# One scale for both quantiser norms, a shared RMS multiplication, and a new order of steps

### What does this kernel compute?

```python
h = h + _L1_ffn_ref(_layernorm(h, axis=-1), ...)      # the layer norm has eps 1e-5

def rmsnorm(x, g):
    return x * lax.rsqrt(mean(x * x, -1) + 1e-6) * g
def activation_quant(x):
    scale = 127.0 / maximum(max(abs(x), -1), 1e-5)
    return clip(round(x * scale), -128, 127) / scale
def bitlinear(x, w, g):
    return activation_quant(rmsnorm(x, g)) @ weight_quant(w).T
up, gate = split(bitlinear(x, w_in, g_in), 2)         # 192 -> 2 x 512
return bitlinear(silu(gate) * up, w_out, g_out)       # 512 -> 192
```

### Which lines change?

The mean over a row of the normalised squares follows from the variance v of the row: with R the product of both root factors, R = 1/sqrt(v (1 + 1e-6) + 1e-11). The rows are no longer multiplied by it. Only the mean is subtracted, in the same VectorE instruction that multiplies by the weight, and the peak is taken of these rows. The factors 1/127 and 1e-5 are folded into one constant, so that the quantising step is max(peak/127, LEAST), with LEAST = (1e-5/127)/R, and its reciprocal is the row's factor. For the product that scales the output, the step is multiplied by RINV (which holds R over 1e-5/127) and by a weight constant. The second norm is done likewise. Steps `minus4`, `coef4`, `norm4`, `floor4`, `floor5` and `coef5` are gone; `var4`, `step4`, `step5` (VectorE) and `rinv5` (GpSimd) are new; `round4` and `round5` wait for the reciprocals instead of `scale4` and `scale5`. The multiplication of y by the second weight goes to VectorE for tiles 2 to 6 of group 1, and stays with GpSimd for the other nine tiles. All positions in `AT` are new; for instance `back00` begins at place 1018 and not 1263.

```diff
+Q_STEP = Q_EPS / 127.0
+GAINED = [(1, j) for j in range(2, J)]
+def gain(g, j):
+    return "dgain5" if (g, j) in GAINED else "gain5"
...
-    steps += [(name, g, p) for name in ("h3", "stats4", "aggr4", "minus4", "coef4", "norm4", "rinv4", "gain4", "peak4", "floor4", "rcp4", "scale4",
+    steps += [(name, g, p) for name in ("h3", "stats4", "aggr4", "var4", "rinv4", "gain4", "peak4", "step4", "rcp4", "scale4",
...
-        steps += [(name, g, j) for name in ("fi", "sgl", "y2", "square", "gain5", "peak5")]
-    return steps + [(name, g, p) for name in ("coef5", "floor5", "rcp5", "scale5", "round5", "q2", "q2t", "q2turn", "out", "o", "store")]
+        steps += [(name, g, j) for name in ("fi", "sgl", "y2", "square", gain(g, j), "peak5")]
+    return steps + [(name, g, p) for name in ("rinv5", "step5", "rcp5", "scale5", "round5", "q2", "q2t", "q2turn", "out", "o", "store")]
...
 ScalarE, round4 and round5
-                    act.wait_ge(*done("scale4", g, p))
+                    act.wait_ge(*done("rcp4", g, p))
...
-                    act.wait_ge(*done("scale5", g, p))
+                    act.wait_ge(*done("rcp5", g, p))
...
 VectorE
+                elif name == "var4":
+                    dve.wait_ge(*done("aggr4", g, p))
+                    dve.tensor_scalar(pair(VAR, p, small_b), aggr_b[:, slice(*PAIRS[p]), 1], (1.0 + RMS_EPS) * Q_STEP ** 2, RMS_EPS * LN_EPS * Q_STEP ** 2,
+                                      ALU.mult, ALU.add).then_inc(sems[name], 1)
                 elif name == "gain4":
-                    dve.wait_ge(*done("norm4", g, p))
-                    dve.tensor_tensor(xb[:, a:b], xb[:, a:b], gin[:].unsqueeze(1).to_broadcast([TT, b - a, D]), ALU.mult).then_inc(sems[name], 1)
+                    dve.wait_ge(*done("aggr4", g, p))
+                    for j in range(*PAIRS[p]):
+                        ins = dve.scalar_tensor_tensor(xb[:, j, :], h[:, g, j, :], aggr_b[:, j, 0:1], gin[:], ALU.subtract, ALU.mult)
+                    ins.then_inc(sems[name], 1)
+                elif name in ("step4", "step5"):
+                    dve.wait_ge(*(done("peak4", g, p) if name == "step4" else done("peak5", g, PAIRS[p][1] - 1)))
+                    dve.wait_ge(*done(f"rinv{name[4]}", g, p))
+                    dve.scalar_tensor_tensor(pair(peak, p, small_b), pair(peak, p, small_b), 1.0 / 127.0, pair(LEAST if name == "step4" else STEP, p, small_b),
+                                             ALU.mult, ALU.max).then_inc(sems[name], 1)
+                elif name == "dgain5":
+                    dve.wait_ge(*done("square", g, j))
+                    dve.tensor_tensor(y2[:, j, :], y2[:, j, :], gout[:], ALU.mult).then_inc(sems[name], 1)
...
 GpSimd
                 elif name == "rinv4":
-                    pool.wait_ge(*done("coef4", g, p))
-                    then(pool.tensor_tensor(t2, rstd, rstd, ALU.mult))
-                    then(pool.tensor_tensor(t2, t2, aggr_b[:, slice(*PAIRS[p]), 1], ALU.mult))
-                    then(pool.tensor_scalar(t2, t2, RMS_EPS, None, ALU.add))
-                    pool.tensor_tensor(pair(RINV, p, small_b), t2, nhalf[:, slice(*PAIRS[p])], ALU.pow).then_inc(sems[name], 1)
+                    pool.wait_ge(*done("var4", g, p))
+                    then(pool.tensor_tensor(pair(RINV, p, small_b), pair(VAR, p, small_b), nhalf[:, slice(*PAIRS[p])], ALU.pow))
+                    pool.tensor_tensor(pair(LEAST, p, small_b), pair(VAR, p, small_b), pair(RINV, p, small_b), ALU.mult).then_inc(sems[name], 1)
-                elif name in ("floor4", "floor5"):
-                    then(pool.tensor_tensor(peak, peak, rinv, ALU.mult))
-                    then(pool.tensor_scalar(peak, peak, Q_EPS, None, ALU.max))
-                    pool.tensor_scalar(scale, peak, 1.0 / 127.0, wsc[0:TT, i:i + 1], ALU.mult, ALU.mult).then_inc(sems[name], 1)
                 elif name in ("scale4", "scale5"):
-                    pool.wait_ge(*done("rcp4" if first else "rcp5", g, p))
-                    then(pool.tensor_tensor(t2, t1, rinv, ALU.mult))
-                    pool.tensor_scalar(scale, t2, 127.0, None, ALU.mult).then_inc(sems[name], 1)
+                    pool.wait_ge(*done("step4" if first else "step5", g, p))
+                    then(pool.tensor_tensor(scale, step, rinv, ALU.mult))
+                    pool.tensor_scalar(scale, scale, wsc[0:TT, i:i + 1], None, ALU.mult).then_inc(sems[name], 1)
-                elif name == "coef5":
-                    then(pool.tensor_scalar(t2, pair(SS, p, small_b), 1.0 / FH, RMS_EPS, ALU.mult, ALU.add))
-                    pool.tensor_tensor(pair(RINV2, p, small_b), t2, nhalf[:, slice(*PAIRS[p])], ALU.pow).then_inc(sems[name], 1)
+                elif name == "rinv5":
+                    then(pool.tensor_scalar(mean, pair(SS, p, small_b), Q_STEP ** 2 / FH, RMS_EPS * Q_STEP ** 2, ALU.mult, ALU.add))
+                    then(pool.tensor_tensor(rinv, mean, nhalf[:, slice(*PAIRS[p])], ALU.pow))
+                    pool.tensor_tensor(pair(STEP, p, small_b), mean, rinv, ALU.mult).then_inc(sems[name], 1)
```

More of the change, by code:

```diff
@@ new lines @@
+    quant=[155, 195, 233, 240, 91, 108, 113, 126, 127, 129, 156, 161, 175, 178, 186, 192],
+    spread=[271, 276, 272, 280, 279, 290, 287, 293],
+    front00=[1, 4, 9, 18, 20, 26, 39, 43, 54, 64, 68, 120, 136, 144, 146, 147, 149, 150, 152, 153, 157, 160, 167, 168, 177, 171, 183, 172, 184, 188, 191, 197, 199, 202, 203, 213, 219, 223, 231],
+    back00=[1018, 1049, 1059, 1079, 1107, 1117, 1124, 1125, 1174, 1180, 1243, 1287, 1286, 1311, 1360, 1395, 1509, 1516, 1524, 1558, 1582, 1661, 1530, 1587, 1596, 1626, 1673, 1691, 1649, 1757, 1766, 1858, 1807, 1846, 1859, 1882, 1891, 1973, 2089],
@@ new lines @@
+    front01=[15, 65, 71, 78, 93, 95, 101, 102, 112, 121, 139, 145, 148, 154, 158, 159, 163, 165, 174, 179, 181, 187, 189, 193, 201, 196, 207, 198, 208, 211, 212, 214, 216, 221, 224, 225, 228, 230, 232],
+    back01=[1097, 1121, 1154, 1202, 1253, 1291, 1303, 1278, 1300, 1338, 1342, 1444, 1381, 1391, 1430, 1433, 1602, 1643, 1667, 1685, 1700, 1781, 1676, 1683, 1703, 1715, 1759, 1845, 1744, 1905, 1929, 1983, 1949, 1955, 1971, 1988, 2019, 2080, 2096],
+    front02=[107, 143, 151, 164, 166, 170, 180, 182, 200, 205, 215, 217, 226, 249, 258, 260, 261, 263, 267, 285, 312, 321, 331, 355, 378, 363, 380, 367, 381, 385, 399, 422, 433, 449, 456, 478, 485, 497, 505],
@@ new lines @@
+    back02=[1276, 1306, 1307, 1322, 1378, 1405, 1427, 1521, 1537, 1559, 1566, 1668, 1634, 1665, 1681, 1709, 1711, 1731, 1741, 1780, 1798, 1958, 1761, 1786, 1825, 1843, 1874, 1961, 1894, 1963, 1972, 2007, 1977, 1986, 2006, 2011, 2049, 2091, 2097],
+    front03=[141, 162, 176, 185, 190, 194, 204, 206, 210, 227, 245, 254, 259, 268, 269, 278, 289, 306, 356, 361, 383, 407, 410, 423, 425, 430, 427, 435, 452, 460, 467, 470, 490, 495, 507, 519, 520],
+    back03=[1335, 1354, 1409, 1519, 1592, 1601, 1595, 1615, 1645, 1737, 1815, 1760, 1787, 1841, 1877, 1892, 1907, 1912, 1936, 1964, 1979, 1978, 1984, 1991, 2063, 1997, 2015, 2027, 2032, 2051, 2100, 2104],
@@ new lines @@
+    front13=[643, 865, 878, 908, 926, 963, 971, 987, 1005, 1058, 1067, 1073, 1091, 1104, 1110, 1141, 1153, 1166, 1176, 1181, 1197, 1204, 1211, 1228, 1221, 1238, 1225, 1241, 1249, 1282, 1293, 1301, 1343, 1351, 1357, 1370, 1374],
+    back13=[1987, 1993, 1996, 2002, 2012, 2021, 2005, 2013, 2023, 2030, 2057, 2033, 2040, 2044, 2048, 2061, 2068, 2069, 2073, 2082, 2086, 2075, 2088, 2095, 2112, 2098, 2103, 2106, 2108, 2111, 2113, 2115],
+    mixer0=[235, 241, 242, 247, 236, 243, 244, 250, 237, 246, 248, 251, 255, 264, 275, 265, 273, 277, 283, 454, 459],
@@ new lines @@
+    rows0=[291, 295, 302, 317, 348, 360, 398],
+    gate0=[252, 253, 296, 343, 476, 541],
+    scan00=[281, 282, 262, 3, 284, 286, 298, 299, 307, 316, 266, 5, 294, 292, 304, 309, 318, 322, 270, 6, 297, 303, 308, 315, 324, 332, 24, 310, 301, 314, 327, 330, 337, 115, 313, 311, 319, 328, 341, 365, 138, 323, 320, 325, 339, 347, 368, 329, 335, 336, 345, 354, 369, 333, 338, 342, 351, 358, 372, 334, 340, 344, 357, 364, 376, 346, 349, 350, 362, 374, 384, 353, 366, 371, 388, 389, 390, 359, 370, 373, 394, 396, 405, 375, 377, 386, 400, 401, 415, 392, 382, 403, 409, 414, 436, 397, 387, 408, 420, 429, 444, 402, 393, 412, 428, 432, 446, 453, 538],
@@ new lines @@
+    mixer1=[524, 526, 535, 543, 551, 559, 570, 578, 566, 568, 572, 587, 601, 603, 608, 615, 632, 661, 720, 732, 798, 899, 905, 910],
+    rows1=[646, 660, 729, 746, 751, 754, 757, 810],
+    gate1=[939, 943, 941, 955, 962, 993],
```

(85 more changed lines are left out.)

71 lines of the change are left out of this document (27 added, 44 removed).

### Where does the old version spend its time?

The page is one execution under the profiler, slowest core; times in us unless marked ns, Lnnn a source line. Parts: engine busy times, 40 slices in busy tenths (PEclk is TensorE's granted clock), DMA queues, the critical chain, the costliest instruction groups (busy, mean ns, idle before and its releaser), DMA issues.

```text
span 494.2 us, 6971 instructions; the slowest of 8 cores (487.9 to 494.2 us)
## 1 busy us (share of the span) xinstructions
PE 421.7 (85%) x1949; PEld 293.4 (59%) x1949; DVE 385.6 (78%) x703; ACT 354.7 (72%) x817; POOL 329.8 (67%) x499
## 2 busy tenths in 40 slices
PE   2799999999999999999999999985666778768455
PEld 2698999876686666777565766541323335434325
DVE  0215540554889999999999999999999999977754
ACT  0234616447999889977999986695748899967664
POOL 0000021202788768999959899998678999999883
PEclk9889999999999999999999999998798989978955
DMA  7995101005940006960009910002393000000001
GB/s 213 214 187 145 58 4 55 1 0 150 277 157 1 0 1 128 196 156 0 2 5 264 268 67 1 0 2 59 112 169 110 1 1 0 1 15 15 21 0 51
DMA packets 17976, 38.39 MB, mean 78 GB/s; under 512 B 3617, under 2 KB 13505, under 8 KB 17842
## 3 DMA queue, kind: packets, MB, share of 16 engines
q1 hardware_dynamic: 16210, 37.73, 30.0%
q10 hardware_dynamic: 1728, 0.21, 0.6%
HBM read 36.53 MB, written 1.40 MB: 77 GB/s over the span
## 4 chain that ended last, share of the span: by engine, by line
PE 34%; DVE 21%; POOL 18%; issue 11%; ACT 11%; DMA 4%; SPq 1%; DVEq 0%; POOLq 0%; ACTq 0%
PE bank L714 10%; DVE ssm_mem L1149 8%; POOL ssm_mem L1293 6%; DVE ssm_mem L1137 4%; DMA front_mem<-in_xt 4%; ACT bank L914 3%; PE bank L661 3%; DVE ssm_mem L1117 3%; PE bank L651 3%; PE bank L604 2%; POOL front_mem L1329 2%; PE bank L680 2%; DVE front_mem L1172 2%; PE bank L576 2%; ACT L914 2%
## 5 line engine op out<-in xcount | busy, mean ns | idle before, releaser
L1293 POOL TENSOR_TENSOR ssm_mem<-ssm_mem 128x448 f32<-128x448 f32 (+1 forms) x192 | 178.5, 948 | 23.8 <-ACT ssm_mem L927 14.3
L714 PE MATMUL bank<-ssm_mem,ident 128*128 128x448 f32 (+1 forms) x384 | 162.5, 535 | 30.3 <-POOL ssm_mem L1293 22.0
L1149 DVE TENSOR_TENSOR_SCAN ssm_mem<-bank,ssm_mem 128x452 f32<-128x452 f32 (+1 forms) x192 | 180.0, 965 | 3.9 <-ACT bank L914 1.6
L714 PEld LDWEIGHTS bank<-ssm_mem,ident 128*128 128x128 f32 x384 | 67.5, 198 | 91.1 <-POOL ssm_mem L1293 60.6
L914 ACT ACTIVATE bank<-ssm_mem,amat 128x448 f32<-128x448 f32 (+1 forms) x192 | 108.1, 578 | 15.1 <-DVE ssm_mem L1149 13.4
L1137 DVE TENSOR_TENSOR ssm_mem<-bank,ssm_mem 128x448 f32<-128x448 f32 (+1 forms) x156 | 82.4, 549 | 3.4 <-PE bank L714 3.3
L1237 POOL TENSOR_TENSOR small<-small,nhalf 112x2 f32<-112x2 f32 (+1 forms) x24 | 16.4, 685 | 49.2 <-ACT small L840 49.2
L1282 POOL TENSOR_TENSOR ssm_mem<-ssm_mem 128x448 f32<-128x448 f32 (+1 forms) x36 | 36.6, 1017 | 12.9 <-PE bank L714 7.7
L680 PE MATMUL bank<-xT,winp 96*128 96x448 f32 (+1 forms) x96 | 36.9, 513 | 2.0 <-ACT ssm_mem L866 1.4
L914 ACT ACT_TABLE_LOAD x28 | 35.9, 1283 | 0.7 <-DVE ssm_mem L1149 0.2
L651 PE MATMUL bank<-xT,wfi 96*128 96x224 f32 (+1 forms) x192 | 35.4, 334 | 0.7 <-ACT ssm_mem L886 0.5
(11 more groups left out here) (158 smaller groups left out, 714.5 us busy)
## 6 DMA issues: line engine op xcount, KB each, us to landing
ssm_mem<-rows_scratch SPq DMA_DIRECT2D x15, 896.0 KB, 10.2
ssm_mem<-rows_scratch SPq DMA_DIRECT2D x16, 672.0 KB, 6.1
front_mem<-in_xt SPq DMA_DIRECT2D x6, 672.0 KB, 12.9
out_tiles<-h SPq DMA_DIRECT2D x6, 168.0 KB, 2.1
ssm_mem<-in_q_in SPq DMA_DIRECT2D x1, 768.0 KB, 17.9
front_mem<-in_xt SPq DMA_DIRECT2D x2, 336.0 KB, 5.0
ssm_mem<-in_x0t SPq DMA_DIRECT2D x1, 588.0 KB, 5.5
wtok<-in_w_tok SPq DMA_DIRECT2D x1, 576.0 KB, 6.4
```

The costliest lines, as they stand in the source:

```text
L714: pe.matmul(images(bank[:, YBANK, :], s), ident[:], carried(st[:, i % STBUF, :], s)[:, :, 1:], start=n == 0, stop=n == N - 1).then_inc(sem ...
L1149: dve.tensor_tensor_scan(st[:, i % STBUF, 0:n], bank[:, i % RATES, 0:n], st[:, i % STBUF, 0:n], 0.0, ALU.mult, ALU.add).then_inc(sems[name ...
L1293: pool.tensor_tensor(part, part, images(bc[:, 1, n, :], s), ALU.mult).then_inc(sems[name], 1)
```

### How long did it take before?

| | |
|---|---|
| time, median of 3 runs | 495.64 us (494.92 to 497.62) |
| span of the profiled execution, slowest core | 494.2 us |
| TensorE busy | 421.7 us, 85% |
| VectorE (DVE) busy | 385.6 us, 78% |
| ScalarE (ACT) busy | 354.7 us, 72% |
| GpSimd (POOL) busy | 329.8 us, 67% |
| chain that ended last, by engine | PE 34%, DVE 21%, POOL 18%, issue 11%, ACT 11%, DMA 4% |

### What was predicted before the run?

The prediction took VectorE and GpSimd as equally full from 400 to 430 us, and GpSimd as leading from 450 to 480 us, which sets the end. Gains of 8 us behind 450 us and 1 us before: 495.6 - 9 = 486.5 us, range 478.5 to 493.5.

### Faster or slower?

New time over old: 0.9584, so faster.

| | before | after |
|---|---|---|
| time, median | 495.28 us | 475.62 us |
| ratio to before | | 0.9584, 95% interval 0.955 to 0.9617 |
| span of the profiled execution | 494.2 us | 471.4 us |
| VectorE busy | 385.6 us | 387.9 us |
| ScalarE busy | 354.7 us | 356.2 us |

What follows compares the result with a forecast made beforehand.

Steps and rivals of the forecast that it cites:

- the shorter chain between the engines: Rounding waits for two engine crossings fewer in each norm; the last pair's closing chain of latencies shortens by about 1 us.
- Before 450 us ... I count 1 us.: Before 450 us, VectorE's added work about cancels GpSimd's relief and the earlier start of the steps; 1 us gained.
- A microsecond taken from GpSimd alone gains little there: From 400 to 430 us VectorE and GpSimd are equally full, 28.9 of 30 us each, so relieving GpSimd alone gains little.
- VectorE gains about 8 us.: VectorE's added work: five multiplications, under 4 us, and some 24 tiny steps, an estimated 4 us; about 8 us in all.
- the five multiplications of the second weight: Five multiplications moved to VectorE, each at most 0.74 us there, so under 4 us added.
- The 24 tiny steps: Some 24 tiny steps added to VectorE, an estimated 4 us.
- GpSimd loses 26 us.: GpSimd sheds about 2.5 us a pair, 20 us over eight pairs, plus 6.3 us of weight multiplications.
- the 6.3 us counted for the five multiplications: Five weight multiplications of 1.27 us each leave GpSimd, adding 6.3 us to its relief.
- Behind 450 us ... 8 us: Behind 450 us GpSimd loses 13 us, VectorE takes some 5 back, the last chain shortens about 1 us; 8 us counted.
- ScalarE loses the row normalisation and two small copies.: ScalarE sheds the row normalisation and two small copies; no size was given.
- The way to the other side: Earlier steps on full VectorE and unready steps delay TensorE and scans by 10 us; 498 us; slower by over 0.5%: 0.09.

### Why was the prediction wrong?

The forecast was 486.5 us, 9 us less than before; measured were 475.6 us, 20 us less. The direction was right, the size was not. Two steps failed: the new order was given no price of its own before the tail, and the shorter chain between the engines was priced at 1 us.

**The main cause of the outcome** is that two halves of the change, the new arithmetic and the new order of steps, pay in full only together. The new order starts the steps of the quantised layer earlier, among the scans: the first rounding of the kernel moved from 339.1 to 300.9 us, the last one of the first norm from 471.3 to 452.3 us. With that VectorE has work to the end, and its idle time after 300 us fell from 25.1 to 4.6 us. This holds only if GpSimd answers these steps soon. With the old arithmetic the same order took 512.8 us, 3.4% more than before; the new arithmetic in the old order took 491.7 us, 0.7% less; both together took 4.2% less. With idle work on GpSimd in place of the work that the arithmetic took from it, the changed kernel took 490.0 us. With two waits for GpSimd put back in the middle of VectorE's chains (the first weight's multiplication for the power, the reciprocal for the output scale), and no work added, it took 485.0 us. So GpSimd's time and the waits for GpSimd each carry a good part of the gain.

**"Before 450 us ... I count 1 us."** This step failed most: it said that up to 450 us VectorE takes up what GpSimd's relief and the earlier start of the steps give back. The last scan started 10.4 us sooner (437.2 against 447.6 us). Of these, 7.1 us were won ahead of the first scan (115.4 against 122.5 us), where the arithmetic changes next to nothing: there TensorE waited 10.4 us and not 13.9 us, and computed 115 and not 123 products of the patch embedding. With the order of the kernel before up to the first scan the changed kernel took 479.8 us, so about 1% of the time comes from the opening. The prediction took the new order as something that goes with the arithmetic and gave it no price of its own.

**"A microsecond taken from GpSimd alone gains little there", as VectorE was as full.** This was wrong. VectorE's busy time hardly changed (385.6 and 387.9 us); what fell was its idle time. GpSimd's relief let VectorE's work be placed earlier without stops, and a comparison of two busy shares does not show that. With the same order, the same chains and 20 us of idle work more on GpSimd, 14 us were lost; the stretch between the first scan and the last, where VectorE is full, grew by 7.9 us (329.7 against 321.8 us). The prediction also took VectorE as full only from 235 us; the slices of the kernel before have it full from about 148 us.

**"VectorE gains about 8 us."** Its busy time rose by 2.3 us. The lengths of its instructions add up to 430.7 us before and 437.4 us after, 6.7 us more, so the term was near in length; what it left out is that instructions overlap on the engine, and more of them after. Inside the term, the five multiplications of the second weight took 3.2 us, as forecast (under 4 us). The 24 tiny steps took 7.5 us and not 4 us: their median is 0.15 us, but one took 2.13 us and another 1.27 us. The multiplication by the first weight, which the forecast left as it was, fell from 14.9 to 11.9 us.

**"GpSimd loses 26 us."** Its busy time fell by 20.8 us, with 77 instructions fewer; the lengths of its instructions fell by 23.5 us (from 343.2 to 319.7 us). The term was somewhat too large. It took the power at 0.85 us, where the medians of the three powers of a pair are 0.69 to 0.72 us in the kernel before, and counted eight operations fewer a pair, where the code has nine (four other small ones and not three). For the 6.3 us counted for the five multiplications nothing came back: with them on GpSimd the kernel took 476.2 us, the same within the intervals.

**"Behind 450 us ... 8 us"**, made of GpSimd's 13 us, less 5 us that VectorE takes back, and about 1 us for a shorter chain of latencies in the last pair. Behind the last scan 12.4 us were won (34.2 against 46.6 us). That GpSimd leads this stretch was right: its busy time there fell from 33.6 to 21.8 us. The 1 us for the chain was the term that failed. With the two waits for GpSimd put back and GpSimd's work there as small as in the change (20.4 us), the stretch took 42.5 us, so the waits, with the places in the list that go with them, are worth 8.3 us. The forecast counted the chain for the last pair alone, but VectorE had waited for GpSimd's floors in nine places from 300 us on, 7.4 us in all. With idle work on GpSimd and no such wait it took 41.9 us. The two effects overlap and do not add up.

**"ScalarE loses the row normalisation and two small copies."** It does, 10.7 us of instructions, but its busy time rose by 1.5 us (354.7 and 356.2 us), as the new order brings it nine more table loads of 1.28 us. The forecast gave the order no price on this engine either.

**The way to the other side**, a new order that holds the scans up behind steps that are not ready, was named with 498 us. It is real: with the old arithmetic in the new order the scans waited behind roundings, the last scan started at 455.6 us, 8 us later than in the kernel before, and the kernel took 512.8 us. The new arithmetic keeps the change clear of it.

What stays open is how well the old arithmetic would do in an order made for it. Only one placement of its steps in the new order was run. Open is also how much of the shorter end is due to TensorE's granted clock, which rose there from 0.72 to 0.83: TensorE's busy time behind the last scan fell by 4.4 us, so at most that much.

### What carries over to other kernels?

Where every engine takes its steps from a fixed list, price a step that another engine must answer by what stands behind it in the list and not by its own length: here a late answer of a 0.23 us operation held a scan up for 2.4 us. Shorten the chain across the engines first and then move its steps ahead into the full part of the kernel; here one half alone won 0.7%, the other alone cost 3.4%, and both together won 4.2%. Judge a nearly full engine by the idle time that it has left up to the end of the kernel, and a new order by what it does in every stage, the opening too, and on every engine: here it cost ScalarE nine table loads, 11.5 us.

### What did the runs show of the hardware?

A small multiplication on VectorE with both inputs in SBUF took many times its shortest length while GpSimd ran without a pause. In the kernel before, VectorE's multiplication by the first weight for one tile:

```profile
362.18 5.46 DVE L1172 TENSOR_TENSOR front_mem<-front_mem,gin 112x192 f32<-112x192 f32 x1
367.56 0.61 DVE L1137 TENSOR_TENSOR ssm_mem<-bank,ssm_mem 128x448 f32<-128x448 f32 x1
```

and GpSimd beside it:

```profile
362.40 2.06 POOL L1293 TENSOR_TENSOR ssm_mem<-ssm_mem 128x448 f32<-128x448 f32 x2
364.43 0.89 POOL L1272 TENSOR_TENSOR ssm_mem<-ssm_mem 128x336 f32<-128x336 f32 x1
365.28 1.05 POOL L1293 TENSOR_TENSOR ssm_mem<-ssm_mem 128x448 f32<-128x448 f32 x1
366.29 1.13 POOL L1303 TENSOR_TENSOR ssm_mem<-ssm_mem 128x448 f32<-128x448 f32 x1
```

The same instruction took 0.34 us at its shortest. Here it ended at 367.64 us, 0.2 us after the last of five GpSimd instructions in a row, and the profile counts its 5.46 us as busy. So part of the full VectorE of the kernel before was probably waiting beside GpSimd: three of the eight multiplications by the first weight, all among the scans, took 2.21, 4.37 and 5.46 us. With the old arithmetic in the new order the same eight took 5.2 us in all and not 14.9 us, so the length hangs on what runs beside them. The Trainium skill says in "SBUF — State Buffer", section "SBUF: two separate sides", that VectorE and GpSimd share one pair of ports as an exclusive lock, that a VectorE operation with two SBUF inputs contends for it with a GpSimd operation that reads SBUF, and that the loser is blocked. By that rule, the trace agrees, with 5.46 us against 0.34 us; the operation sat out five GpSimd instructions and not one. No run isolates it, so the lock is not shown as the cause.

The length of a tiny VectorE instruction is not its cost either. From the chain of work that ended last, in the kernel after (start us, us on the chain; L1199 is the quantising step, L1192 the peak):

```profile
448.16 0.15 DVE small_b L1199
448.31 0.06 DVE small_b L1177
448.38 0.26 DVE small_b L1192
448.64 0.07 DVE small_b L1205
```

`var4` (L1177) and the reciprocal (L1205) have a median length of 0.15 us each, but hold the chain for 0.06 and 0.07 us when the engine is full.
